# A mixture-of-experts phase on 39 shared blocks, fetched through an inverse table, with GpSimd's fetches ahead of its returns

**Profile.** How to read it: one execution, slowest core, us unless ns; L and a number is a source line. 1 busy time by engine, 2 the same in 40 slices (tenths; PEclk the granted TensorE clock), 3 DMA queues, 4 the chain that set the end, 5 groups by cost and what they waited for, 6 DMA issues and landing times.

```text
span 302.3 us, 5865 instructions
## 1 busy us (share of the span) xinstructions
PE 238.1 (79%) x1926; PEld 221.6 (73%) x1926; DVE 139.4 (46%) x560; ACT 136.7 (45%) x264; POOL 160.3 (53%) x192
## 2 busy tenths in 40 slices
PE   7648899999999958966478607899986999999600
PEld 7547799899899946565265507899975999999600
DVE  5698663315123684799457634451101111342405
ACT  3136528795467214621225507465660555563200
POOL 5355637777437737732607750127777665555730
PEclk9999999999999997995579957999996899999955
DMA  7983213233993321110001114111116124321124
GB/s 215 346 232 95 61 37 99 79 86 93 200 296 87 89 82 54 53 35 0 2 0 45 52 52 125 44 47 54 53 55 192 44 81 138 118 72 54 52 85 158
DMA packets 30556, 28.43 MB, mean 94 GB/s; under 512 B 3560, under 2 KB 25072, under 8 KB 30528
## 3 DMA queue, kind: packets, MB, share of 16 engines
q1 hardware_dynamic: 24704, 17.75, 19.3%
q0 software_dynamic: 4768, 9.79, 11.9%
q10 hardware_dynamic: 1056, 0.53, 0.6%
HBM read 15.23 MB, written 12.82 MB: 93 GB/s over the span
## 4 chain that ended last, share of the span: by engine, by line
PE 48%; DVE 18%; POOL 13%; issue 10%; DMA 8%; ACT 1%; POOLq 1%; DVEq 0%; SPq 0%; ACTq 0%
PE bank L1276 18%; PE bank L1262 17%; POOL slots_in L502 9%; DVE xs L1038 3%; PE bank L1250 2%; POOL y_rows L513 2%; DMA slots_out<-yb_pack 2%; PE bank L1316 2%; PE bank L1212 2%; PE bank L1319 2%; DMA y_rows<-final_rows 1%; DMA y_rows<-slots_out,slot_of 1%; DVE xT_pack L990 1%; POOL final_rows L526 1%; DVE stats L726 1%
## 5 line engine op out<-in xcount | busy, mean ns | idle before, releaser
L1262 PE MATMUL bank<-xT_pack,w_block 128*128 128x128 f32 x680 | 92.3, 281 | 4.9 <-DVE xT_pack L990 4.9
L1276 PE MATMUL bank<-w_sb,act 128*128 x680 | 90.2, 279 | 1.4 <-issue 0.9
L1262 PEld LDWEIGHTS bank<-xT_pack,w_block 128*128 128x128 f32 x680 | 84.6, 196 | 6.6 <-DVE xT_pack L990 6.6
L1276 PEld LDWEIGHTS bank<-w_sb,act 128*128 128x128 f32 x680 | 83.5, 195 | 2.0 <-issue 2.0
L591 ACT ACTIVATE act<-bank 128x512 f32<-128x512 f32 x85 | 50.8, 598 | 66.1 <-PE bank L1262 65.9
L585 ACT COPY w_block<-w_sb 128x512 f32 x85 | 51.7, 614 | 13.8 <-issue 13.8
L491 POOL DMA_INDIRECT xb_first<-xn_rows,row_in x39 | 37.2, 954 | 23.4 <-issue 11.3
L990 DVE COPY xT_pack<-bank 128x512 f32<-128x512 f32 (+3 forms) x32 | 16.3, 511 | 55.9 <-PE bank L1250 49.6
L513 POOL DMA_INDIRECT y_rows<-slots_out,slot_of x32 | 30.5, 954 | 21.3 <-DMA slots_out<-yb_pack 12.2
L502 POOL DMA_INDIRECT slots_in<-xn_numbered,slot_of x32 | 30.9, 965 | 19.8 <-DVE slot_of L831 10.4
L526 POOL DMA_INDIRECT final_rows<-xb_first,row_of x23 | 22.1, 961 | 30.9 <-DVE xb_first L1010 24.3
(11 more groups left out here) (172 smaller groups left out, 269.7 us busy)
## 6 DMA issues: line engine op xcount, KB each, us to landing
w_sb<-in_L_ffn_w SPq DMA_DIRECT2D x8, 512.0 KB, 8.0
xb_pack<-slots_in SPq DMA_DIRECT2D x10, 258.0 KB, 3.7
slots_in<-numbered SPq DMA_DIRECT2D x6, 387.0 KB, 6.3
y_rows<-final_rows SPq DMA_DIRECT2D x8, 256.0 KB, 4.0
xs<-in_L_attn_x SPq DMA_DIRECT2D x4, 256.0 KB, 3.6
out<-xs SPq DMA_DIRECT2D x8, 128.0 KB, 1.9
slots_out<-yb_pack SPq DMA_DIRECT2D x7, 128.0 KB, 2.8
slots_out<-yb_pack SPq DMA_DIRECT2D x4, 192.0 KB, 2.1
```

The lines of the kernel that those rows point to most:

```text
L1262: mm = nc.tensor.matmul(h_of(c)[:, q * P:(q + 1) * P], w1_block[c % WIDE_BUFS][:, q * P:(q + 1) * P], xT_pack[n % 2][:, j * P:(j + 1) * P] ...
L1276: mm = nc.tensor.matmul(y_ps[n % 2][:, j * D:(j + 1) * D], act[c % WIDE_BUFS][:, q * P:(q + 1) * P], w2_sb[:, bass.ds(at + q * D, D)], sta ...
```

**Timings so far.**

| what | before |
|---|---|
| time, median of three runs | 304.22 us |
| the profiled execution, its span | 302.3 us |
| mean granted TensorE clock | 0.914 |
| TensorE matmul busy | 238.1 us (79%) |
| VectorE busy | 139.4 us (46%) |
| ScalarE busy | 136.7 us (45%) |
| GpSimd busy | 160.3 us (53%) |
| chain that ended last, by engine | TensorE 48%, VectorE 18%, GpSimd 13%, issue 10%, DMA 8% |

**Computes.**

```python
def ffn(x):                     # x: 2048 x 128, router_w: 8 x 128, w1: 8 x 128 x 512, w2: 8 x 512 x 128
    probs = softmax(x @ router_w.T)
    topv, topi = top_k(probs, 2)
    topv = topv / (topv.sum(-1) + 1e-9)
    cw = (one_hot(topi, 8) * topv[..., None]).sum(1)
    h = gelu(einsum('td,edh->teh', x, w1))
    y = einsum('teh,ehd->ted', h, w2)
    return einsum('te,ted->td', cw, y)
def attn(x):
    Q, K, V = x @ Qw, x @ Kw, x @ Vw
    return softmax(causal(Q @ K.T / sqrt(128))) @ V
x = x + 0.5 * ffn(layernorm(x))
x = x + attn(layernorm(x))
x = x + 0.5 * ffn(layernorm(x))
```

**Modification.** The last expert phase now uses the 39 shared blocks of the first one. The place of each row is computed as in the first phase (route 2 by `place_first`, route 3 by `place_second`). The one-hot matmuls give two numbers for each block row: the token, and the pick with one added, zero where no row is there. From both VectorE computes the row that the result returns to; a block row that nobody owns goes to a row of its own in a region apart. The normed rows are stored once in memory (`xn_rows2`) and fetched by the token numbers. The tables with a number beside each row, their filling, the scatters and the loads of packs are gone. The results of all 39 blocks are kept in `y_last`. GpSimd's order in the last phase is: nine fetches, the norm of group 1, the returns of the first three packs, all thirty later fetches, all other returns. Both groups are combined behind the expert phase.

```diff
-BLOCKS = (SHARED_BLOCKS, GROUPS * MAX_BLOCKS)      # 39 and 2 * 23
-PHASE_STARTS = (0, SHARED_BLOCKS, sum(BLOCKS))
+PHASE_STARTS = (0, SHARED_BLOCKS, 2 * SHARED_BLOCKS)
-APART_PACKS = [1, 2] + [PACK] * 10 + [2, 1]
+LAST_PHASE_PACKS = [1, 2, 3, 3] + [1, 2, 3, 4, 4] + [4, 4, 3, 2, 2, 1]
...
 GpSimd
             normalise_rows(2)
-            pool.wait_ge(xn_ready, 2 * GT)
-            pool.wait_ge(slots_numbered, 16 * 2 * FILL_PARTS)
-            pool.wait_ge(second_copied[0], 2)
-            scatter(2)
-            for n in range(PACKS, PACKS + RETURNED_AHEAD):
+            for n in range(PACKS, sure_end(1)):
+                gather_in(n)
+            normalise_rows(3)
+            for n in range(PACKS, sure_end(1) - 1):
                 store_final(n)
-            pool.wait_ge(second_copied[1], 2)
-            scatter(3)
-            for n in range(PACKS + RETURNED_AHEAD, ALL_PACKS):
-                if n - PACKS in RETURN_WAITS:
-                    pool.wait_ge(h_ready, PHASE_STARTS[1] + RETURN_WAITS[n - PACKS])
+            for n in range(sure_end(1), ALL_PACKS):
+                gather_in(n)
+            for n in range(sure_end(1) - 1, ALL_PACKS):
                 store_final(n)
...
 VectorE
+            def route_last():
+                yield from pick(3)
+                yield True
+                yield from place_second(3)
+                yield from slots_of_picks(3)
+                yield from one_hot(3)
+                dve.wait_ge(rows_written, 4)
+                v.tensor_tensor(row_in[1][:, SURE_BLOCKS:MAX_BLOCKS], row_ps[:, 0:both],
+                                row_so_far[:, 0, SURE_BLOCKS:MAX_BLOCKS], ALU.add).then_inc(rows_known, 1)
+                v.tensor_copy(row_in[1][:, MAX_BLOCKS:SHARED_BLOCKS], row_ps[:, both:LATER_BLOCKS]).then_inc(rows_known, 1)
+                yield True
+                yield from experts_later(1)
...
+            attend(1, lambda u: next_part(third_route) if u in THIRD_PIECES else None)
...
             def beside_last(s):
-                if s < MAX_BLOCKS:
+                if s == 0:
+                    rest(rstd_of(GT, GT))
+                elif 2 <= s < SURE_BLOCKS + 2:
                     next_part(pieces)
-                if s in LAST_COMBINES:
-                    combine(2, pair_of(LAST_COMBINES.index(s)))
-
-            expert_phase(1, beside_last)
-            rest(gates(3))
-            for q in range(GT // 2):
-                combine(3, pair_of(q))
+                elif s > 1:
+                    next_part(late_gates)
...
+            def rows_ended():
+                rest(pieces)
+                rest(finals_last())
+
+            expert_phase(1, beside_last, rows_ended)
+            for g in range(GROUPS):
+                for q in range(GT // 2):
+                    combine(GROUPS + g, pair_of(q))
...
 TensorE, attention: the row matmuls of route 2
                     mix(*units[u])
+                    if a and u == THIRD_ROWS_BESIDE:
+                        rows(2)
...
 TensorE, last expert phase: behind the nine sure blocks
+                    if waits_for_rows:
+                        for j in range(len(blocks_of(n))):
+                            second_product(n, j)
+                        rows(3)
+                        turn(n + 1)
```

More of the change, by code:

```diff
@@ L207, in macaron @@
         xn_ready = sem("xn_ready")
-        xn_stored = [sem(f"xn_stored{g}") for g in range(GROUPS)]
+        xn_stored = [sem(f"xn_stored{r}") for r in range(2 * GROUPS)]
         one_hots, rows_written, rows_known = sem("one_hots"), sem("rows_written"), sem("rows_known")
@@ L300, in pack_of, with sure_end @@
             return max(n for n in range(ALL_PACKS) if PACK_STARTS[n] <= c)
-        def group_of_pack(n):
-            return 0 if n < LAST_PACKS else 1
         def rows_of_pack(n):
[L308 to L313, removed]
+            return slice(PACK_STARTS[n] * P, (PACK_STARTS[n] + len(blocks_of(n))) * P)
+        def sure_end(m):
+            return m * PACKS + SURE_PACKS[m]
         def packs_until(n, first):
@@ L323, in first_product_at @@
             for n in packs_of_phase(m):
-                yield n, len(blocks_of(n)) - 1 if n == SURE_PACKS - 1 else min(1, len(blocks_of(n)) - 1)
+                yield n, len(blocks_of(n)) - 1 if n == sure_end(m) - 1 else min(1, len(blocks_of(n)) - 1)
         def offset_reader(eng, regs, m):
             known = {}
-            later = (SURE_BLOCKS, MAX_BLOCKS)[m]
             def at(c):
                 b = c - PHASE_STARTS[m]
-                begins, end = (0, later) if b < later else (later, BLOCKS[m])
+                begins, end = (0, SURE_BLOCKS) if b < SURE_BLOCKS else (SURE_BLOCKS, SHARED_BLOCKS)
                 if (b - begins) % OFFSETS == 0:
-                    if b == later:
+                    if b == SURE_BLOCKS:
                         eng.wait_ge(routed, GROUPS * (m + 1))
@@ L378, in store @@
                 sp.dma_start(there, yb_pack[k][:, 0:size, :]).then_inc(y_stored[k], 16)
[L380 to L389, removed]
             def load_final(g):
-                tiles = final_rows[g * ROWS:(g + 1) * ROWS, :].rearrange("(p n) d -> p (n d)", p=P)
+                tiles = final_rows[UNOWNED + g * ROWS:UNOWNED + (g + 1) * ROWS, :].rearrange("(p n) d -> p (n d)", p=P)
                 for q in range(GT // 2):
@@ L396, in load_final, with store_rows @@
                                  tiles[:, part]).then_inc(final_loaded[g][q], 16)
+            def store_rows(r):
+                g = r % GROUPS
+                sp.wait_ge(xn_ready, r * GT)
+                sp.dma_start(xn_rows2[g * GT * P:(g + 1) * GT * P, :].rearrange("(p t) d -> p t d", p=P), xn[g][:]
+                             ).then_inc(xn_stored[r], 16)
             for n in range(PACKS):
                 store(n)
[L400 to L412, removed]
+            store_rows(2)
+            store_rows(3)
             o_tiles = out.rearrange("b (t p) d -> p (b t) d", p=P)
@@ L417, in store_out @@
                 sp.dma_start(o_tiles[:, t:t + 2, :], xs[:, t:t + 2, :]).then_inc(out_stored, 16)
+            sp.wait_ge(returned[0], 16 * MAX_BLOCKS)
+            load_final(0)
             for t in range(0, GT, 2):
                 store_out(t)
-            for n in range(ALL_PACKS - PACK_BUFS, ALL_PACKS):
-                sp.wait_ge(final_stored[n % PACK_BUFS], 16 * transfers_until(n, LAST_PACKS, PACK_BUFS))
+            sp.wait_ge(returned[1], 16 * (SHARED_BLOCKS - MAX_BLOCKS))
             load_final(1)
@@ L482, in gather_in @@
             def gather_in(n):
[L484 to L489 removed]
+                m = 0 if n < PACKS else 1
+                if n == m * PACKS:
+                    pool.wait_ge(xn_stored[GROUPS * m], 16)
+                    pool.wait_ge(rows_known, 3 * m + 1)
+                if n == PACKS:
+                    pool.wait_ge(xT_ready, PACKS)
+                if n == sure_end(m):
+                    pool.wait_ge(xn_stored[GROUPS * m + 1], 16)
+                    pool.wait_ge(rows_known, 3 * m + 3)
+                tokens = (xn_rows, xn_rows2)[m][0:(GT if n < sure_end(m) else TILES) * P, :]
                 for c in blocks_of(n):
+                    b = c - PHASE_STARTS[m]
                     pool.indirect_dma_start(
[L492 to L504 removed]
+                        xb[:, b, :], None, tokens,
+                        bass.IndirectOffsetOnAxis(ap=row_in[m][:, b:b + 1], axis=0)).then_inc(x_fetched[n], 16)
             def gather(g):
[L508 removed]
+                end = (FIRST_DONE_PACKS[0], PACKS)[g]
                 for n in range(end - PACK_BUFS, end):
@@ L518, in store_final @@
             def store_final(n):
[L520 removed]
+                pool.wait_ge(finals_known, 1 if n < sure_end(1) else 2)
                 pool.wait_ge(y_copied, n + 1)
[L522 removed]
+                for c in blocks_of(n):
                     b = c - PHASE_STARTS[1]
[L524 to L525 removed]
                     pool.indirect_dma_start(
[L527 to L528 removed]
+                        final_rows, bass.IndirectOffsetOnAxis(ap=final_row[:, b:b + 1], axis=0),
+                        y_last[:, b, :], None).then_inc(returned[0 if b < MAX_BLOCKS else 1], 16)
             normalise_rows(0)
@@ L563, in second_row_tiles @@
                                          scale=rstd[:, GT + t:GT + t + 1]).then_inc(second_rows, 1)
-            def set_numbered(q):
-                first, end = (i * MAX_BLOCKS // len(NUMBERED_BESIDE) for i in (q, q + 1))
-                nc.scalar.copy(numbered[:, first:end, 0:D],
-                               w1_sb[:, first * D:end * D].rearrange("p (n d) -> p n d", d=D)).then_inc(numbered_set, 1)
             def exp_logits(r):
@@ L598, in expert_phase @@
                 copy_w1(first + 3)
+                late = range(first + SURE_BLOCKS, first + SURE_BLOCKS + H_BANKS) if m else ()
                 for c in range(first, end):
                     gelu(c)
-                    if c + H_BANKS < end:
```

(104 more changed lines are left out.)

256 lines of the change are left out of this document (86 added, 170 removed).

**Outcome.** Run time went down by 3.0%.

The changed kernel takes 293.56 us (median of four runs, 293.23 to 296.23) against 303.83 us for the kernel before on the same chip: a ratio of 0.970, 95% interval 0.965 to 0.975. It is 3.0% faster. The profiled execution has a span of 291.6 us, 10.7 us less than the 302.3 us of before.

What follows compares the result with a forecast made beforehand. GpSimd's transfers were taken to set the end: 63 x 1.27 us from 204 us, last start about 282.5, plus 12.2 us, gives a 294.7 us span; about 8.5 us off the 304.2 us median predicts 295.7 us (289.5 to 301.5).

Steps and rivals of the forecast that it cites:

- the fills and other small work: Over the whole kernel: removing table fills and small work may give 1 us beyond the 294.7 us span.
- GpSimd's row, predicted at 78.5 us from the first start to the last: Last expert phase: 30 fetches then 33 returns, 1.27 us each, issued from 204 us, last starting about 282.5 us.
- what stands behind the last return: End of the kernel: from the last return's start to the span's end stays 12.2 us.
- TensorE's end, predicted at 267 us: Last expert phase: thirty more blocks after the nine sure ones take TensorE to about 267 us.
- Full flow: Last expert phase: TensorE runs 182 matmuls in 20 us at full clock, about 1.87 us a block.
- The wait itself: Last expert phase: TensorE waits near 8 us after the nine sure blocks end at 200 us, for the rows.
- The attention later by 6 us: Attention beside the third group's one-hot, row matmuls and placing: 6 us allowed, so it ends near 179 us.
- The rows known at 204 us: Last expert phase: the fourth group's rows, needed before block 9, are known at 204 us.
- GpSimd's row starts when the rows are known: Last expert phase: GpSimd issues its fetches and then returns from 204 us, when the rows are known.
- The strongest way to be slower: Routing paced one piece a block also slows attention; rows 10 us later, time about 306 us; slower overall had chance 0.06.

**Why the prediction was right, and where it was off.**

I predicted 295.7 us (range 289.5 to 301.5), from a span of 294.7 us and perhaps 1 us less for the fills and other small work that the change removes. Measured were 293.56 us and 291.6 us. Against 294.7, GpSimd's row of transfers started 2.8 us sooner, took 0.1 us longer, and left 0.4 us less behind its last return. What the removed fills gave, no run isolates.

**The main cause.** The end of the kernel before was set by TensorE's blocks in the last phase, with GpSimd's returns waiting for them: its 59 transfers from 204.5 us on took 85.6 us, about 12 of them waits. The change took seven of the 46 blocks away (13 us at 1.87 us a block) and lets the phase's TensorE work begin at 175.4 instead of 182.1 us, so TensorE ends 18.1 us sooner (266.5 for 284.6 us). Only 10.4 us of that reach the end, because GpSimd has as many transfers as before, 78, and now runs 63 of them in one row from 201.2 to 279.8 us. Of the 10.4 us, 7.0 are a shorter row (78.6 for 85.6 us: the waits are gone, four transfers are added) and 3.4 are a row that begins sooner. With part of TensorE's work doubled, so that it ended 8.8 us later, the kernel was no slower within the interval (ratio to before 0.973 for 0.970). With six fetches left out it was 6.0 us faster in the span (ratio 0.949) with TensorE's end unchanged. The kernel before, with half of the second product left out in its last 26 blocks and TensorE's end 11.9 us sooner for it, was already 2.1% faster, and its 59 transfers took 75.9 us. The 3.4 us of the sooner begin were not tested alone.

**GpSimd's row, predicted at 78.5 us from the first start to the last: right, by 0.1 us partly by chance.** It took 78.6 us for 63 transfers. I wrote 63 x 1.27 = 80 us and then set the last start 78.5 us behind the first; from the first start to the last there are 62 steps, 78.7 us. The steps were 1.25 us for fetches and 1.26 to 1.27 for returns, and one return of 1.53 us added 0.6 us. The rule that followed, that what stands behind the last return stays at 12.2 us, held too: 11.8 us. The Trainium skill, in "GPSIMD Engine Reference", section "When to use GPSIMD", says that a pair of GpSimd's cores makes the descriptors of each transfer issued there. Which cores work no run shows; the trace is in line with it in that each transfer holds the engine for 0.95 us and the next is 1.25 us behind it, with the DMA engines 18% busy between 240 and 260 us.

**TensorE's end, predicted at 267 us: right in the number, 266.5, by two misses that cancel.** Full flow stayed at 181 matmuls in 20 us. The first block behind the wait for the rows was turned and copied at 204.2 us, 4.5 us sooner than my 208.7 (rows known at 204, 4.7 us to the copy). From there to the end the thirty blocks took 62.3 us, 4 us more than the 58.3 that I left. TensorE did 97 matmuls from 204 to 220 us, at a mean granted clock of 0.76, where full flow gives 145; the sum had no term for that. The wait itself, put near 8 us, was 6.0 us (197.7 to 203.7).

**The attention later by 6 us: mis-sized.** Its vector work ended at 176.2 us, 3.3 us later than before. From the attention's first maximum to that point VectorE took 19.5 us instead of 14.5 (156.67 to 176.19, and 158.46 to 172.91), so the added vector work (one-hots and placing of the third group) made that stretch 5.1 us longer. But the attention began 1.8 us sooner, which the allowance left out.

**The rows known at 204 us: mis-sized, the largest miss.** They were known at 197.7 us. Ranks to rows took 11.6 us (186.1 to 197.7), close to the 12.8 us of the first phase. I had allowed too much for what stands ahead of them: from the attention's end to the ranks it took 9.9 us, and my 204 left 12.2 (204 less 12.8 less 179). The 6.3 us are 2.8 from the attention's end, 2.3 from this and 1.2 from the stretch behind it.

**GpSimd's row starts when the rows are known: this step failed.** It started 3.4 us after that, at 201.2 us, since three returns of the third pack stood in front; they had waited for VectorE's copy of the results at 195.4 us. So a row start predicted at 204 us was 2.8 us late although the rows were 6.3 us sooner. So two misses cancel here too: the row started near its forecast because the rows were sooner and the returns stood in front. That gap was no loss: with those returns put behind the fetches the kernel was no faster (ratio 0.979, last return 2.2 us later), as GpSimd only idled longer, 4.99 us, before the rows were known.

**The order of GpSimd's transfers: not in the sum, and not free.** My sum counts transfers and would be the same for any order. With fetches and returns mixed, each return three packs behind the fetches (a pack is one to four blocks), the kernel lost 1.9% (ratio 0.989 for 0.970), because TensorE then got a block in about 2.5 us and GpSimd waited 3.0 us for its results. With a lead of six packs the ratio was 0.976, an interval (0.970 to 0.981) that overlaps that of the change. Fetching ahead keeps the two engines from waiting on each other; it does not lower the floor.

**The strongest way to be slower**, routing that paces itself by one piece a block and makes the rows known at 214 us, did not occur: VectorE worked 15.8 of the 21 us from 176 to 197 us, and the rows were known at 197.7 us.

**What to carry to other kernels.**

When two engines run nearly level, price both: taking work from the one that sets the end pays only down to the other's floor, here 10.4 of 18.1 us. For an engine that issues transfers, count them: 62 steps at 1.27 us gave the row within 1 us, and here the next gain lies in fewer transfers, not in fewer matmuls. In these runs the order of the transfers mattered only as long as one engine waited for the other; give the fetches enough lead, and then leave it. And check a forecast term by term: two of the times in this one were close because misses cancelled.

**What the runs showed of the hardware.**

Windows of the early part, kernel before and kernel after, columns as above.

```profile
12.00:30.00 18.00, 10.59 (x110) 9.83 (x110) 15.76 (x76) 7.77 (x18) 10.48 (x12) 1.00 0.71 189
```
```profile
12.00:30.00 18.00, 11.79 (x119) 10.94 (x119) 15.77 (x75) 8.22 (x18) 10.71 (x14) 0.58 0.68 196
```

The granted clock differs between executions in stretches where TensorE works with gaps. From 12 to 30 us it was 1.00 before (2.4 GHz) and 0.58 after, that is mostly at 1.2 GHz, with almost the same matmuls. It is not the change that did it: the kernel before with half of some second products left out, whose edit acts in the last phase alone, had 0.62 there. The attention of group 0 shows it too: from 110 to 150 us the clock was 0.79 in the kernel after and 0.72 to 0.73 in the three kernels with another order of transfers. These came to the last phase's first fetch at 173.7 to 174.4 us instead of 172.6, with nothing changed ahead of it. I take the clock to be the reason, but no run isolates it. Differences below 2 us between these kernels are therefore not to be read as effects of an edit unless the length of GpSimd's row of transfers shows them, and even that varies by up to 1.6 us, as follows.

A fetch held GpSimd for 0.94 us and a return for 0.96 us, so in a row fetches started every 1.25 us and returns every 1.26 us, whether the two kinds alternated or not. One return near the end took longer: 1.53 us in the kernel after, 2.58 us where TensorE had more to do and where six fetches were left out, 2.32 us in both mixed kernels, and none over 1.02 us in the kernel whose fetches came ahead of three returns. In the kernel after it began at 270.36 us, while SyncE issued stores of the first group's output (267.93 to 271.45 us); in the others with such a return it fell beside these stores too. But in the kernel without one the stores also ran beside the returns (from 268.37 us), so they alone do not bring it about, and the cause stays open.
